# Moving a batch's row normalisation and the split of its queries into the third unit, and its row turns behind the last probabilities

**Profiler page.** How to read it: one execution, slowest core, us unless ns; L and a number is a source line. 1 busy time by engine, 2 the same in 40 slices (tenths; PEclk the granted TensorE clock), 3 DMA queues, 4 the chain that set the end, 5 groups by cost and what they waited for, 6 DMA issues and landing times. The chain is left out here.

```text
span 1093.8 us, 25117 instructions
## 1 busy us (share of the span) xinstructions
PE 894.7 (82%) x8732; PEld 530.0 (48%) x8732; DVE 765.0 (70%) x1499; ACT 675.9 (62%) x1174; POOL 538.3 (49%) x616
## 2 busy tenths in 40 slices
PE   4766779999966799999999999999999997734920
PEld 3443334444432456655665566556655664414710
DVE  5889787888841566777778677768776877445526
ACT  5786956667733467766776677667766775501610
POOL 2443480000035557566856775677567653414750
PEclk9878999999988899999999999999999998855975
DMA  9973020000009011001110111011001000044659
GB/s 304 366 234 106 1 77 1 0 0 0 1 17 335 26 36 35 27 21 46 36 35 19 44 34 34 19 44 34 24 30 44 26 22 13 12 143 148 210 234 382
DMA packets 56496, 87.97 MB, mean 80 GB/s; under 512 B 7152, under 2 KB 29680, under 8 KB 55408
## 3 DMA queue, kind: packets, MB, share of 16 engines
q1 hardware_dynamic: 50288, 70.35, 19.0%
q0 software_dynamic: 3840, 12.59, 3.4%
q10 hardware_dynamic: 2304, 4.20, 1.0%
HBM read 59.06 MB, written 27.79 MB: 79 GB/s over the span
## 5 line engine op out<-in xcount | busy, mean ns | idle before, releaser
L1037 POOL TENSOR_TENSOR sm<-sm,mx 128x512 f32<-128x512 f32 x128 | 130.4, 1040 | 128.8 <-DVE mx L1237 128.8
L1111 ACT ACTIVATE pT<-bank 128x512 f32<-128x512 f32 x256 | 139.9, 603 | 40.6 <-PE bank L1384 34.3
L1232 DVE TENSOR_TENSOR sm<-bank,amask 128x512 f32<-128x512 f32 x128 | 82.4, 685 | 45.6 <-PE bank L1370 44.9
L1242 DVE TENSOR_REDUCE mxa<-bank 128x4 f32<-128x512 f32 x128 | 82.1, 683 | 15.6 <-PE bank L1370 15.0
L649 POOL TENSOR_TENSOR rr<-sc,root 128x1 f32<-128x1 f32 x16 | 8.8, 551 | 163.0 <-DVE sc L751 163.0
L1105 ACT ACTIVATE sm<-sm 128x512 f32<-128x512 f32 x128 | 77.7, 638 | 10.6 <-POOL sm L1037 10.2
L1413 PE MATMUL bank<-pT,vaug 128*32 128x128 f32 x2048 | 83.3, 281 | 0.0
L262 PE MATMUL bank<-attn_w,xTp 128*128 128x512 f16 x192 | 75.0, 390 | 10.1 <-ACT qkf L1122 7.5
L1237 DVE TENSOR_REDUCE mx<-sm 128x4 f32<-128x512 f32 x128 | 81.2, 677 | 0.0
L1400 PE MATMUL bank<-ident_f,sm 128*128 128x128 f32 x512 | 72.6, 283 | 8.5 <-ACT sm L1105 8.1
L263 PE MATMUL bank<-attn_w,xTp 128*128 128x512 f16 x192 | 74.4, 387 | 0.0
(11 more groups left out here) (298 smaller groups left out, 2370.2 us busy)
## 6 DMA issues: line engine op xcount, KB each, us to landing
yrows<-oad SPq DMA_DIRECT2D x32, 256.0 KB, 2.9
attn_w<-yrows SPq DMA_DIRECT2D x16, 512.0 KB, 8.6
w_raw<-experts_dram SPq DMA_DIRECT2D x16, 288.0 KB, 2.9
wsplit<-w_two SPq DMA_DIRECT2D x16, 288.0 KB, 2.1
w_all<-wsplit SPq DMA_DIRECT2D x2, 2304.0 KB, 12.3
x<-x_dram SPq DMA_DIRECT2D x16, 256.0 KB, 8.7
ctxT<-ctxT_dram SPq DMA_DIRECT2D x16, 256.0 KB, 6.1
raw<-ffn_gate_dram SPq DMA_DIRECT2D x4, 1024.0 KB, 9.6
```

Of the source, the lines that this page charges most:

```text
L1037: nc.gpsimd.tensor_tensor(sm4[n % 4][:], sm4[n % 4][:], bc(mx4[n % 4][:].rearrange("p (h a) -> p h a", a=1), [P, 4, P]), ALU.subtract).the ...
L1111: nc.scalar.activation(pT[n % 4][:].rearrange("p h q -> p (h q)"), bank[BP[n % 2]][:], ACT.Copy if n < 8 else ACT.Exp).then_inc(t_out, 1)
L1232: nc.vector.tensor_tensor(sm4[n % 4][:], bank[BS[n % 2]][:].rearrange("p (h k) -> p h k", h=4), bc(amask[b.p][:].rearrange("p (a k) -> p a ...
L1242: nc.vector.tensor_reduce(mxa[:, e, 4 * u:4 * u + 4], bank[BS[e]][:].rearrange("p (h k) -> p h k", h=4), AX, ALU.max)\
```

**Starting point.**

| what | before |
|---|---|
| median of 3 runs | 1091.02 us |
| profiled execution, its own time | 1095.58 us |
| span in the profile | 1093.8 us |
| TensorE matmul (PE) busy | 894.7 us (82%) |
| VectorE (DVE) busy | 765.0 us (70%) |
| ScalarE (ACT) busy | 675.9 us (62%) |
| GpSimd (POOL) busy | 538.3 us (49%) |
| PE busy in the stretch 480 to 880 us | 76.94, 77.37, 77.32, 77.28, 77.49 us of each 80 us |
| DVE busy in the same stretches | 60.46, 61.37, 59.24, 59.81, 59.02 us |
| ACT busy in the same stretches | 56.91, 57.10, 58.88, 57.15, 56.24 us |
| granted TensorE clock there | 1.00 (of full speed) |
| ACT exponential, 128x512, mean | 638 ns |
| ACT copy of probabilities, 128x512, mean | 603 ns |

**Reference program.**

```python
x = x + _L0_xattn_ref(_layernorm(x), ctx_2048, mask_BxS2_bk0)
x = x + _L0_ffn_ref(_layernorm(x), ...)
x = x + _L1_xattn_ref(_layernorm(x), mask_Bx1xSxS_fk0, ctx_2048, Wq, Wk, Wv, Wo, gate)
x = x + _L1_ffn_ref(_layernorm(x), gate_w, w1, w2, w3)

def _L1_xattn_ref(hidden_states, attention_mask, adapter, Wq, Wk, Wv, Wo, gate):
    # 32 heads of 16
    q, k, v = (split_heads(hidden_states @ W, q_len) for W in (Wq, Wk, Wv))
    q = q * cos + _rotate_half(q) * sin
    k = k * cos + _rotate_half(k) * sin
    w = softmax(einsum('bhqd,bhkd->bhqk', q, k) * inv_sqrt_d + attention_mask)
    attn_output = einsum('bhqk,bhkd->bhqd', w, v)
    a_k, a_v = (split_heads(adapter @ W, adapter_len) for W in (Wk, Wv))
    a_scores = tanh(gate) * softmax(einsum('bhqd,bhkd->bhqk', q, a_k) * inv_sqrt_d)
    attn_output = attn_output + einsum('bhqk,bhkd->bhqd', a_scores, a_v)
    return attn_output.transpose(0, 2, 1, 3).reshape(bsz, q_len, hid) @ Wo
```

**Modification.**

- VectorE's normalisation of `following` goes from u = 0 to u = 2.
- The high part of `following`'s rows (ScalarE) goes from u = 1 to the end of u = 2.
- The high part of the queries (ScalarE) and their low part (VectorE) go from u = 3 to u = 2, each in front of the part of the adapter keys.
- ScalarE's copy of the turned queries goes from the end of u = 4 into u = 5, behind the exponentials and in front of the high keys; that of the turned adapter keys from the end of u = 6 into u = 7, behind the exponentials and in front of the probability copies.
- TensorE turns the rows of `following` behind the probabilities of u = 7, not in front, and ScalarE copies them out behind that unit's probability copies.

The instructions and their shapes stay the same.

```diff
--- before.py
+++ after.py
@@ -1168,8 +1168,6 @@
                             copy_oT(b2, u // 2)
                         if u == 0 and b0:
                             copy_qk(b0, 0, q_done, q_out, q_rot)
-                        if u == 1 and following:
-                            high_x(act, following)
                         if u == 1 and b0:
                             copy_qk(b0, 1, k_done, k_out, k_rot)
                             act.wait_ge(w_loaded, b0.at(16, 16))
@@ -1185,32 +1183,32 @@
                             nc.scalar.activation(logits[:, bass.ds(b4.at(1), 1), :].rearrange("p a e -> p (a e)"),
                                                  bank[BO[0]][:, 0:E], ACT.Copy).then_inc(lg_out, 1)
                         if u == 2 and b0:
+                            high(b0, 0, rot[0][:], q_rot, tq_done, q_hi)
                             high(b0, 2, bank[BGEN[1]][:].rearrange("p (h d) -> p h d", d=HD), ak_done, ta_done, ak_hi)
-                        if u == 3 and b0:
-                            high(b0, 0, rot[0][:], q_rot, tq_done, q_hi)
+                        if u == 2 and following:
+                            high_x(act, following)
                         if u == 3 and b1:
                             copy_stack(b1, 1, tk_done)
                         if u == 4 and b0:
                             copy_v(b0, 0, v_done, v_out)
                         if u == 5 and b0:
+                            copy_stack(b0, 0, tq_done)
                             high(b0, 1, rot[1][:], k_rot, tk_done, k_hi)
                         if u == 6 and b0:
                             copy_v(b0, 1, av_done, av_out)
+                        if u == 7 and b0:
+                            copy_stack(b0, 2, ta_done)
+                        if b:
+                            copy_pT(b, 2 * m)
+                            copy_pT(b, 2 * m + 1)
                         if u == 7 and following:
                             wait(act, v_done, following.at(1))
                             copy_xT(act, following, BGEN[1])
-                        if b:
-                            copy_pT(b, 2 * m)
-                            copy_pT(b, 2 * m + 1)
                         if u == 0 and b3:
                             act.wait_ge(otr_done, b3.at(1, 1))
                             wait(act, wo_done, b3.at(1))
                             nc.scalar.activation(oTp[0][:].rearrange("p k t -> p (k t)"), bank[BGEN[0]][:], ACT.Copy)\
                                 .then_inc(otr_hi, 1)
-                        if u == 4 and b0:
-                            copy_stack(b0, 0, tq_done)
-                        if u == 6 and b0:
-                            copy_stack(b0, 2, ta_done)
                 run_steps(act, 5, step, large=True, begin=1)
 
             @block.vector
@@ -1305,11 +1303,13 @@
                         if u == 0 and b1:
                             copy_stack(b1, 2, ta_done)
                             low(b1, 1, rot[1][:], k_hi, tk_done, k_lo)
-                        if u == 0 and following:
+                        if u == 2 and following:
                             b = following
                             if b.i is None and b.off == 2:
                                 dve.wait_ge(p3_rstd, 1)
                             normalise(dve, b)
+                        if u == 2 and b0:
+                            low(b0, 0, rot[0][:], q_hi, tq_done, q_lo)
                         if u == 0 and b4:
                             b = b4
                             dve.wait_ge(p4_rstd, b.at(1, 1))
@@ -1338,8 +1338,6 @@
                             nc.vector.tensor_copy(ve4[:], st4[:, 0:1])
                             l4(nc.vector.bn_aggr(mv4[:], st4[:]))
                             nc.vector.tensor_scalar(ve4[:], mv4[:, 1:2], LN_EPS, None, ALU.add).then_inc(p3_done, 1)
-                        if u == 3 and b0:
-                            low(b0, 0, rot[0][:], q_hi, tq_done, q_lo)
                         if u == 3 and b4:
                             dve.wait_ge(p4_xT, b4.at(1, 1))
                             wait(dve, lg_done, b4.at(1))
@@ -1502,11 +1500,6 @@
                     if u == 6 and b0:
                         pe.wait_ge(st_dve, b0.at(3, 1))
                         project(g1, ctxp[b0.p], 2, av_done)
-                    if u == 7 and following:
-                        pe.wait_ge(x_lo, following.at(1, 1))
-                        if b0:
-                            pe.wait_ge(st_act, b0.at(3, 2))
-                        turn_x(pe, following, g1)
 
                 def general_late(at, u):
 
@@ -1544,6 +1537,11 @@
                     if u == 6 and b0:
                         pe.wait_ge(av_out, b0.at(1, 1))
                         turn_half(b0, 2, 0, g1, ta_done)
+                    if u == 7 and (following := at(0)):
+                        pe.wait_ge(x_lo, following.at(1, 1))
+                        if b0:
+                            pe.wait_ge(st_act, b0.at(3, 2))
+                        turn_x(pe, following, g1)
 
                 def step(at):
                     for u in range(NU):
```

**After the run.** Run time went down by 0.59%.

The changed kernel takes 1084.48 us (median of 14 runs, 1082.09 to 1087.46) against 1091.13 us before (median of 14 runs). The ratio is 0.9941, with a 95% interval of 0.9928 to 0.9954. So it is 6.65 us faster. The predicted time was 1084.5 us.

A forecast was written before the change was run, and what follows sets the result against it. TensorE, over 95% busy, was taken to set the pace of the attention pipeline. Gains of 0.65 and 0.2 less 0.45 us a step, over 13 to 15 steps, took 6 to 7 us off 1091.0: 1084.5 us, range 1077 to 1091.5.

The forecast's parts named there:

- The main cause: TensorE before the key turns: its wait for VectorE's low half of the attention output goes, 0.65 us a step gained.
- the sign of every term: Per step: attention-output wait gains 0.65 us, exponentials gain 0.2 us, turned rows lose 0.45 us.
- The idle time that was to take the work: VectorE, third unit: 2.52 us idle before the adapter keys just fits normalisation and low queries, about 2.7 us.
- The exponentials: Softmax chain starts over a microsecond earlier without low queries in the fourth unit; 3.0 us of waits vanish, 0.2 us a step.
- The new order of the turned rows: Step end: ScalarE's chain takes about 5.5 us against 5.14 us; TensorE stands some 0.45 us a step before the query projection.
- The sum: Whole pipeline: 0.65 + 0.2 - 0.45 = 0.4 to 0.5 us a step, over 13 to 15 steps 6 to 7 us.
- The feared outcome, 1096 us: ScalarE chain without overlap (6.1 us), projection stands 1 us a step, filled third unit delays VectorE's residual add: 1096 us.

The follow-up runs named there:

- the eight traces: One trace each of the kernel before, the full change and the six experiment kernels; their medians run from 1082.31 to 1096.16 us.

**Why the prediction was right, and where its terms were off.**

The prediction was 1084.5 us and the kernel took 1084.48 us. The main cause was right, and so was the sign of every term. That the number fits to hundredths is luck: a step gained 0.65 us where 0.4 was forecast, but the gain ran over fewer steps than were counted. A step here is the distance from one ScalarE copy of the next batch's turned rows to the next such copy, in the full pipeline, read from one trace of each kernel.

**The main cause, right.** The kernel is bound by TensorE in its attention pipeline (over 95% busy before), and the longest recorded wait of its matmuls there was for VectorE. VectorE had the next batch's normalisation, which nobody needed yet, in front of the low half of the attention output, and TensorE stood for that before it turned the keys: 8.3 us between 400 and 880 us, about 13 steps. With the normalisation in the third unit the wait is gone. The evidence is from both sides. Moving the normalisation and the high part of its rows alone took the wait from 8.3 to 0.4 us and the kernel from 1091.64 to 1085.24 us (ratio 0.9944, 0.9926 to 0.9962). The full change with these two put back waited 9.2 us again and took 1092.09 us (ratio 1.001). This part is worth 37.12 - 36.39 = 0.73 us a step; 0.65 was forecast. The recorded wait fell by less, (8.3 - 0.4) / 13 = 0.61 us a step, and where the other 0.12 us comes from is not shown. The prediction also said that the normalisation lay right ahead of the low half. Between them on VectorE came the router's normalisation and a pair of maxima. Here are they and the low half (L1322) in one step before:

```profile
651.96 0.95 DVE L1317 TENSOR_SCALAR l4x<-x,mv,rs 128x512 f32 x1
652.82 1.27 DVE L1242 TENSOR_REDUCE mxa<-bank 128x4 f32<-128x512 f32 x2
654.02 0.68 DVE L1322 TENSOR_TENSOR oTp<-bank,oTp 128x512 f16<-128x512 f32 x1
```

That changes how much was freed, as the last section shows.

**The idle time that was to take the work, right.** VectorE's 2.52 us of idle in the third unit did hold the normalisation and the low half of the queries, with 0.28 and 0.57 us left over. They took 0.82 + 0.85 = 1.67 us there, not the 2.7 us that their lengths at the old places gave.

**The exponentials, right in the effect and with half the reason.** The prediction said that the 3.0 us of waits for exponentials vanish because the low half of the queries leaves VectorE's fourth unit, and put 0.2 us a step on it. With the whole change they did vanish, but with only the rows and the query halves moved they stood at 3.0 us, unchanged (step 36.39 us, as with the rows alone). What ended before the exponentials was ScalarE's own copy of the turned queries. Here is ScalarE before, at the border of the fifth and sixth unit (timeline; L1148 is the copy, L1105 the exponentials):

```profile
668.92 1.08 ACT L1111 ACTIVATE pT<-bank 128x512 f32<-128x512 f32 x2 [0.17 <-PE bank L1384]
669.89 1.03 ACT L1148 ACTIVATE stT<-bank 128x1024 f16<-128x1024 f16 x1
670.79 1.16 ACT L1105 ACTIVATE sm<-sm 128x512 f32<-128x512 f32 x2
```

The engine is never idle between the copy and the exponentials, so an earlier input alone could not bring these forward; another order was needed too. And the copy cannot simply go behind them: with the rows and the copy moved but the query halves left, the exponentials waited for GpSimd's subtraction, TensorE waited for the copy instead (2.1 us on matmuls, 5.4 us on weight loads), and the step grew from 36.39 to 36.62 us. With both moved it was 36.26 us. So the pair gives 0.13 us a step, less than the 0.2 that was forecast, and neither half of it gives anything alone. The prediction left out what comes in its place: wherever both are moved, TensorE waits 1.5 us more for the attention output that VectorE scales (the same matmuls stood 0.0 us before). 3.0 - 1.5 us over 13 steps is 0.12 us, near the 0.13.

**The new order of the turned rows, right in sign and too large.** The prediction said that ScalarE's chain from the adapter values to the turned rows takes about 5.5 us, longer than the 5.14 us after which TensorE had begun the next projection, and that TensorE would stand 0.45 us a step. The chain was sized well (5.46 us from its start to the projection); but 5.5 - 5.14 is 0.36 and not 0.45, and 0.36 us is what the wait measured in the one step read closely. On average it is 0.31 us a step (4.0 us in 13 steps), and the step grew by 0.33 us with this part alone on the kernel before and by 0.21 us on top of the rest. By itself it made the kernel 4.4 us slower (1096.16 us, ratio 1.0046, 1.0029 to 1.0063). So part of what the change gains is given back: the full change without it took 1082.31 us (ratio 0.9917), 2.2 us less than with it. The intervals of those two overlap; that the part costs time rests on the step (36.26 against 36.47 us) and on the run of this part alone.

**The sum, right by luck.** Forecast 0.65 + 0.2 - 0.45 = 0.4 us a step, with 0.4 to 0.5 used over 13 to 15 steps; measured 0.73 + 0.13 - 0.21 = 0.65 us. Of the 15 distances between copies of turned rows the last ten are those of the full pipeline, and they fell together from 371.52 to 364.88 us, by 6.64 us, which is the 6.65 us of the medians. The first five fell from 178.57 to 177.05 us in the two traces. That 1.52 us is no sure gain: the second distance alone, 35.49 us before and 33.88 after, lies anywhere from 33.05 to 37.04 us in the eight traces, in no order of what was changed; and from the last copy to the end of the span the trace after takes 1.48 us more (229.31 against 227.83 us; 226.8 to 229.9 in the eight). So the gain of a step was too small in the forecast and the number of steps too large, and the two errors cancelled.

**The feared outcome, 1096 us, did not come.** It needed the chain without overlap (6.1 us; it took 5.46) and the residual add pushed back by the filled third unit. The residual add still had to wait for TensorE's projection, 0.95 us in one step after and 0.87 us in one before, so VectorE reached it in time.

**What to carry to other kernels.**

On an engine that runs in program order, look at what stands in front of the instruction that the bottleneck waits for, and whether anyone needs it yet: work for the batch ahead belongs where that engine would stand idle anyway, if the idle time is long enough (here 2.52 us for 1.67 us of work). Before you credit an earlier input with an earlier start, check that the consuming engine is idle in front of it; here it was busy, and only a swap on that engine helped, and only once the input came earlier too. Where stages repeat, compare the length of a step and count the steps that really gain: variants 0.1 to 0.2 us a step apart could be told by it where medians of 6 to 14 runs overlapped. And when a change has several parts, run each alone: one part gave nearly all of the gain, and another took a third as much back.

**What the runs showed of the hardware.**

Moving a VectorE instruction changed its length, which I had not expected. The normalisation (L236, 128x512 f32, SBUF to SBUF) took 17.15 us for 12 instructions between 400 and 880 us before and 9.60 us after, while the router's normalisation (L1317), which moved up into the place left free, went from 15.04 to 17.88 us for 12. VectorE and GpSimd at that place, before and after (timelines, one fence for each engine and kernel):

```profile
650.55 1.49 DVE L236 TENSOR_SCALAR lnx<-x,mv_all,rstd 128x512 f32 x1
651.96 0.95 DVE L1317 TENSOR_SCALAR l4x<-x,mv,rs 128x512 f32 x1
```

```profile
650.03 1.72 POOL L1025 TENSOR_TENSOR rot<-qkf,rope 128x512 f32<-128x512 f32 x1
```

```profile
640.64 1.72 POOL L1025 TENSOR_TENSOR rot<-qkf,rope 128x512 f32<-128x512 f32 x1
```

In both kernels the VectorE instruction that comes during the long GpSimd multiplication ends just behind it, whichever it is: 652.04 against 651.75 before, and 642.64 (641.15 + 1.49) against 642.36 after, 0.29 and 0.28 us later. In the third unit the normalisation again ends 0.29 us behind a GpSimd instruction (648.20 against 646.75 + 1.16 = 647.91), and is short because little of that one was left.

This holds throughout. The eight traces have 256 instances of these two normalisations. 224 of them end 0.27 to 0.30 us behind a GpSimd instruction, of seven different lines, and took 0.68 to 1.49 us. The other 32 began when no GpSimd instruction was at work, or one in its last 0.12 us, and took 0.54 or 0.55 us each.

The Trainium skill, page "SBUF — State Buffer", section "SBUF: two separate sides", says that a VectorE instruction in a two-port mode and a GpSimd instruction exclude each other from a shared pair of ports for a whole instruction, and that the loser fully blocks. By that rule the traces agree: VectorE's instruction ends a fixed 0.27 to 0.30 us behind the GpSimd one in all 224. That VectorE runs these instructions in such a mode is not seen in a trace, and no run here took GpSimd's instruction away, so the ports as the reason stay a reading.

It means that the first unit was not freed of the whole 1.49 us, because the router's normalisation, now first there, takes over the blocked time. From the start of the first normalisation to that of the low half of the attention output it is 643.76 - 641.15 = 2.61 us now, against 654.02 - 650.55 = 3.47 us in one step before and 690.81 - 686.90 = 3.91 us in the next, so about 1 us was freed.
